# New token layout, straight-line engine orders for the front part, 95 expert tiles, and TensorE products of constants in waits

### What is the reference?

```python
x = x + L0_attn(layernorm(x), ...)      # conv, q/k/v, gates, scan over tokens, group norms, Wo
x = x + L0_xattn(ctx, ctx, layernorm(x), ssm_kernel, D, 8)
x = x + L0_ffn(layernorm(x), router_w, w_gate, w_up, w_down)

# xattn, 16 heads of 8 rows; its rows are the tokens of x
kv = einsum('bhil,bhjl->bijhl', k, v)
out = causal_convolution(kv, ssm_kernel) + kv * D
out = einsum('bijhl,bhil->bjhl', out, q)

# ffn
top_w, top_i = top_k(softmax(x @ router_w.T), 4)
out = sum over the four: (silu(x @ wg.T) * (x @ wu.T)) @ wd.T * weight
```

### What does the change do?

- The tokens of a sequence are stored in another order: x goes in with the tokens as (row of a head, head) instead of (head, row), and the result is turned back. ScalarE writes the transposed input into the old order for the attention part, and the attention output and its gate into the new one. The products of the cross attention are laid out so that their sums can be transposed where they lie; the copy to `cv` is gone.
- The loops of the front part become functions, one for each stage, called in a written order on each engine: an own order for the first and the last groups, and one loop for groups 6 and 7 in between. Stages of a group lie closer together (the scatter is five steps behind and no longer six). The first column of `gam` is cleared once and no longer in each step.
- 95 tiles are run and no longer 96.
- `keep_clock` multiplies constants into a PSUM bank that nothing reads: 16 products before the last group's sums are transposed, 8 before its expert rows are, and 20 before the first tile.
- At the end, five of the sixteen sequences are summed by TensorE in PSUM and copied out by ScalarE.

```diff
+ON_PE = (1, 4, 7, 10, 13)
...
-        yq = YB[:, 0:PAIRS].rearrange("p (n q) -> p n q", q=NQ)
-        y_heads = YB[:, 0:PAIRS].rearrange("p (n h q) -> p n h q", h=XH, q=NC * G)
+        yq = YB[:, 0:PAIRS].rearrange("p (n q h) -> p n q h", q=NC * G, h=XH)
+        y_heads = YB[:, 0:PAIRS].rearrange("p (n q h) -> p n h q", h=XH, q=NC * G)
...
-        prod = prod_f[:, :].rearrange("p (n q) -> p n q", q=NQ)
+        prod = prod_f[:, :].rearrange("p (q n h) -> p n q h", q=NC * G, h=XH)
...
+        sums = [bank[:, at:at + C] for bank in (pA, pB, pC) for at in (0, 512)]
...
# GpSimd
+            context_pairs_a(0)
+            input_factors(0)
+            context_pairs_b(0)
+            input_factors(1)
+            input_factors(2)
+            input_factors(3)
+            query_factors(0)
...
+            for i in range(6, NG):
+                input_factors(i)
+                expert_factors(i - 4)
+                query_factors(i - 3)
+                context_pairs_a(i - 2)
+                context_pairs_b(i - 2)
+                scatter_a(i - 5)
+                scatter_b(i - 5)
+                scatter_c(i - 5)
+                scatter_d(i - 5)
...
+            expert_factors(NG - 2)
+            query_factors(NG - 1)
+            scatter_a(NG - 3)
+            scatter_b(NG - 3)
+            scatter_c(NG - 3)
+            scatter_d(NG - 3)
+            expert_factors(NG - 1)
+            scatter_a(NG - 2)
...
+            scatter_a(NG - 1)
...
# TensorE
+            def keep_clock(n):
+
+                for _ in range(n):
+                    nc.tensor.matmul(pY[:, 0, 0:2 * P], ident, CST[:, 0:2, :], start=True, stop=True)
...
+            def sums_T(g):
+                if g == NG - 1:
+                    y_out.done(pe, g, 8)
+                    keep_clock(16)
+                redd.done(pe, g, 3)
+                oT_out.done(pe, g + 1)
+                for b in range(G):
+                    for c in range(NC):
+                        at = (c * G + b) * XD * P
+                        last = nc.tensor.transpose(as_tok(pT)[:, b, c * P:(c + 1) * P], prod_f[:, at:at + P], ident)
+                last.then_inc(y2_tr.sem, 1)
+
+            def expert_T(g):
+                if g == NG - 1:
+                    keep_clock(8)
+                h_ready.done(pe, g)
+                transposed(hn, pT, h_tr)
...
+            toeplitz_0(NG - 1)
+            toeplitz_1(NG - 1)
+            rank_chosen(NG - 3)
+            o_T(NG - 1)
+            toeplitz_2(NG - 1)
+            toeplitz_3(NG - 1)
+            toeplitz_4(NG - 1)
+            sums_T(NG - 2)
+            toeplitz_5(NG - 1)
+            project_o(NG - 1)
+            toeplitz_6(NG - 1)
+            toeplitz_7(NG - 1)
+            expert_T(NG - 2)
+            logits_of(NG - 2)
+            query_T(NG - 1)
+            rank_chosen(NG - 2)
+            sums_T(NG - 1)
+            expert_T(NG - 1)
+            logits_of(NG - 1)
+            rank_chosen(NG - 1)
...
+            keep_clock(20)
             pe.wait_ge(gu_in, 32)
             pe.wait_ge(high_in, 48)
             pe.wait_ge(gathered[0], 16)
...
-            down(NTILE - 1, NB - 1, owner_of(NB - 1))
+            down(NTILE - 2, NB - 2, owner_of(NB - 2))
+
+            for j, n in enumerate(ON_PE):
+                pe.wait_ge(z_in[n], 16)
+                for k in range(TOPK):
+                    nc.tensor.matmul(sums[j], ident, z_rows[n][:, k * C:(k + 1) * C], start=(k == 0), stop=False)
+                nc.tensor.matmul(sums[j], ident, X2[:, n, :], start=False, stop=True).then_inc(comb_mm, 1)
...
# ScalarE
+            def input_out(g):
+                xn_tr.done(act, g)
+                if first(g):
+                    act.wait_ge(const_in[0], 16 * 2)
+                for c in range(NC):
+                    nc.scalar.activation(xnT[:, c, :, KC - 1:].rearrange("p b (h j) -> p b h j", j=XD),
+                                         as_chan(pV)[:, c, :].rearrange("p (b j h) -> p b h j", b=G, j=XD),
+                                         ACT.Copy).then_inc(xnT_ready.sem, 1)
...
+            for j, n in enumerate(ON_PE):
+                act.wait_ge(comb_mm, j + 1)
+                nc.scalar.activation(X2[:, n, :], sums[j], ACT.Copy).then_inc(comb_out, 1)
...
# VectorE
             def sum_products(g, step):
-                n = NQ * XD * XD >> (step + 1)
+                n = XD * P >> (step + 1)
                 if step:
                     redd.done(dve, g, step)
-                nc.vector.tensor_tensor(prod_f[:, 0:n], prod_f[:, 0:n], prod_f[:, n:2 * n], ALU.add).then_inc(redd.sem, 1)
-
-            def sum_rows():
-                n = NQ * XD
-                a_, b_ = (prod_f[:, k * n:(k + 1) * n].rearrange("p (j h q) -> p j h q", j=XD, h=XH) for k in range(2))
-                nc.vector.tensor_tensor(cv.rearrange("p (q h j) -> p j h q", q=NC * G, h=XH), a_, b_, ALU.add)\
-                    .then_inc(cv_ready.sem, 1)
+                parts = prod_f[:, :].rearrange("p (q x) -> p q x", q=NC * G)
+                nc.vector.tensor_tensor(parts[:, :, 0:n], parts[:, :, 0:n], parts[:, :, n:2 * n], ALU.add).then_inc(redd.sem, 1)
...
+            add_attention(NG - 1)
+            query_stats(NG - 1)
+            sum_ranks(NG - 3)
+            places(NG - 3)
+            weight_sum(NG - 3)
+            count_chosen(NG - 3)
+            weights_to_rows(NG - 3)
+            count_on(NG - 3)
+            find_four(NG - 2)
+            choose(NG - 2)
+            one_hot(NG - 2)
+            products_c(NG - 1)
+            products_a(NG - 1)
+            products_b(NG - 1)
+            products_d(NG - 1)
+            add_products(NG - 1)
+            add_rows(NG - 1)
+            weight_sum(NG - 2)
+            pick_ranks(NG - 2)
+            add_conv(NG - 1)
+            expert_stats(NG - 1)
...
             for n in range(B):
+                if n in ON_PE:
+                    continue
                 dve.wait_ge(z_in[n], 16)
...
-        "x": a["x"], "ctx_t": ctx_t, "w_qk": chunked(np.concatenate([wq, wk], axis=1)), "w_v": chunked(wv),
+        "x": a["x"].reshape(B, XH, XD, C).transpose(0, 2, 1, 3).reshape(B, T, C), "ctx_t": ctx_t, "w_qk": chunked(np.concatenate([wq, wk], axis=1)), "w_v": chunked(wv),
...
-    return r.results[0]["out_0"]
+    return r.results[0]["out_0"].reshape(B, XD, XH, C).transpose(0, 2, 1, 3).reshape(B, T, C)
```

More of the change, by code:

```diff
@@ L65, in first, with on_dve @@
     return isinstance(g, int) and g == 0
+def on_dve(n):
+    return n - sum(m < n for m in ON_PE)
 def pair_offset(s):
@@ L156, in program @@
         PART3 = taken[0]
-        qT, cv, hn, hT = (high(G * C) for _ in range(4))
+        qT, hn, hT = (high(G * C) for _ in range(3))
         PART4 = taken[0]
@@ L443, in _ @@
         def _(pool):
-            for s in (*factor, gam_ready, pairs):
+            for s in (*factor, pairs):
                 pool.sem_inc(s.sem, s.per)
@@ L449, in _, with pairs_of @@
                 pool.memset(rows_[:, :, WEIGHT + 1:], 0.0).then_inc(half_set, 1)
-            pool.wait_ge(half_set, 4)
+            pool.memset(gam, 0.0).then_inc(half_set, 1)
+            pool.wait_ge(half_set, 5)
+            def pairs_of(first, last):
+                for s in range(first, last):
+                    n, off = XD - s, pair_offset(s)
+                    nc.gpsimd.tensor_tensor(kvp[:, :, off:off + n], ctxm[:, :, 0:n], ctxm[:, :, s:XD],
+                                            ALU.mult).then_inc(pairs.sem, 1)
             def norm_factors(g, i):
@@ L699, in _, with input_T, project_k @@
-            for i in range(NG + 6):
-                body(i)
+            def input_T(g):
+                ig_ready.done(pe, g - 1)
+                xn_ready.done(pe, g)
+                if first(g):
+                    pe.wait_ge(const_in[0], 16 * 2)
+                transposed(xn, pV, xn_tr)
+            def project_k(g):
+                xnT_ready.done(pe, g)
+                if first(g):
+                    pe.wait_ge(const_in[1], 16 * 2)
+                by_token(pK, feature, WQK[:, :, C:2 * C], k_mm)
@@ new lines, in convolve @@
+            def convolve(g):
+                if first(g):
+                    pe.wait_ge(taps_set, 1)
+                if first(g):
+                    pe.wait_ge(half_set, 5)
+                for c in range(NC):
+                    for j in range(KC):
+                        last = nc.tensor.matmul(as_chan(pT)[:, c, :].rearrange("p (b t) -> p b t", b=G), TAPS[:, c, j, :],
+                                                xnT[:, c, :, j:j + T], start=(j == 0), stop=(j == KC - 1))
+                last.then_inc(conv_mm.sem, 1)
@@ new lines, in memory_weighted @@
+            def memory_weighted(g):
+                x1_ready.done(pe, g - 1)
+                memsq.done(pe, g)
+                if first(g):
+                    pe.wait_ge(cw_ready, 1)
+                for b in range(G):
+                    for c in range(NC):
```

(416 more changed lines are left out.)

1164 lines of the change are left out of this document (719 added, 445 removed).

### What did one profiled run look like?

How to read it: one execution, slowest core, us unless ns; L and a number is a source line. 1 busy time by engine, 2 the same in 40 slices (tenths; PEclk the granted TensorE clock), 3 DMA queues, 4 the chain that set the end, 5 groups by cost and what they waited for, 6 DMA issues and landing times.

```text
span 524.1 us, 9835 instructions
## 1 busy us (share of the span) xinstructions
PE 415.6 (79%) x2459; PEld 365.9 (70%) x2460; DVE 367.5 (70%) x997; ACT 262.7 (50%) x555; POOL 274.4 (52%) x336
## 2 busy tenths in 40 slices
PE   1997989999979979998685040999999999999300
PEld 0786979898878968887584030888888888888200
DVE  3287499999997987999896831355555555555398
ACT  2548585887868867797544020434343434333000
POOL 2051062636575783758885674265556465666400
PEclk9999999999998989999858555899999999999855
DMA  8966400000110100201013956654444454440298
GB/s 302 358 191 253 209 22 1 21 1 1 43 65 20 55 33 22 86 21 65 21 68 124 360 178 205 178 176 140 145 149 144 138 151 142 149 125 2 76 408 317
DMA packets 36180, 67.70 MB, mean 129 GB/s; under 512 B 6563, under 2 KB 27184, under 8 KB 35376
## 3 DMA queue, kind: packets, MB, share of 16 engines
q1 hardware_dynamic: 28464, 49.93, 28.8%
q0 software_dynamic: 7680, 17.33, 9.2%
HBM read 43.37 MB, written 28.05 MB: 136 GB/s over the span
## 4 chain that ended last, share of the span: by engine, by line
PE 38%; DVE 25%; POOL 15%; issue 12%; ACT 6%; DMA 2%; POOLq 1%; DVEq 0%; SPq 0%; ACTq 0%
PE pB L727 11%; POOL xs_scratch L488 7%; PE pC L740 5%; POOL z_scratch L502 5%; DVE WGU L1283 3%; PE pC L660 3%; DVE prod L973 3%; PE pA L539 3%; DVE prod L984 3%; PE pA L719 3%; DVE prod L976 2%; PE pY L547 2%; PE pA L531 2%; ACT WGU L809 2%; PE pB L531 2%
## 5 line engine op out<-in xcount | busy, mean ns | idle before, releaser
L502 POOL DMA_INDIRECT z_scratch<-YB,scol x96 | 94.4, 983 | 76.4 <-issue 52.5
L727 PE MATMUL pB<-WGU,YB 128*128 x384 | 100.6, 385 | 0.0
L727 PEld LDWEIGHTS pB<-WGU,YB 128*128 128x128 f32 x384 | 73.9, 193 | 10.3 <-issue 0.2
L925 ACT ACTIVATE YB<-pB 128x128 f32<-128x128 f32 x96 | 26.7, 278 | 90.3 <-PE pB L727 90.3
L1258 DVE COPY YB<-pY 128x128 f32<-128x128 f32 x96 | 28.0, 292 | 59.7 <-PE pY L735 59.5
L547 PE MATMUL pY<-YB,TOEP 128*128 128x144 f32 x256 | 60.7, 321 | 2.8 <-ACT YB L801 2.8
L740 PE MATMUL pC<-WDN,YB 128*128 x192 | 57.9, 384 | 0.0
L488 POOL DMA_INDIRECT xs_scratch<-WGU,place x32 | 45.2, 1412 | 10.8 <-issue 10.5
L478 POOL TENSOR_TENSOR YB<-ctx_f 128x512 f32<-128x512 f32 (+3 forms) x64 | 50.5, 823 | 0.3 <-issue 0.3
L488 POOL DMA_INDIRECT xs_scratch<-PAY,place x32 | 43.9, 1373 | 10.7 <-issue 10.4
L919 ACT ACTIVATE YB<-pA 128x256 f32<-128x256 f32 x96 | 36.9, 385 | 18.4 <-PE pA L719 18.3
(11 more groups left out here) (168 smaller groups left out, 991.6 us busy)
## 6 DMA issues: line engine op xcount, KB each, us to landing
WGU<-z_scratch SPq DMA_DIRECT2D x16, 512.0 KB, 10.0
YB<-xs_scratch SPq DMA_DIRECT2D x48, 136.0 KB, 2.1
prod<-xs_scratch SPq DMA_DIRECT2D x48, 136.0 KB, 2.1
WGU<-in_w_gu SPq DMA_DIRECT2D x1, 4870.0 KB, 15.7
xs_scratch<-zeros SPq DMA_DIRECT2D x1, 4352.0 KB, 22.4
WDN<-in_w_dn SPq DMA_DIRECT2D x1, 4096.0 KB, 15.7
X<-in_x SPq DMA_DIRECT2D x8, 256.0 KB, 2.9
ctx_f<-in_ctx_t SPq DMA_DIRECT2D x8, 256.0 KB, 2.6
```

The lines of the kernel that those rows point to most:

```text
L502: pool.indirect_dma_start(out=z_dram, out_offset=bass.IndirectOffsetOnAxis(scol[:, u:u + 1], 0), in_=res[u % NR], in_offset=None, bounds_c ...
L727: last = nc.tensor.matmul(pB[:, (u % 2) * 512:(u % 2) * 512 + 2 * INNER], xgT[u % 2][:, k * P:(k + 1) * P], WGU_E[:, bass.ds(e * NC + k, 1 ...
```

### How long did it take before?

| | us |
|---|---|
| median of three runs | 525.45 |
| the profiled execution, its own time | 526.22 |
| its span | 524.1 |
| TensorE busy | 415.6 (79%) |
| VectorE busy | 367.5 (70%) |
| ScalarE busy | 262.7 (50%) |
| GpSimd busy | 274.4 (52%) |

### Did it help?

Run time went down by 1.6%.

| | us |
|---|---|
| before, median of four runs | 524.93 (522.3 to 525.79) |
| with the change, median of four runs | 515.83 (515.59 to 516.95) |
| ratio, 95% interval | 0.984 (0.980 to 0.988) |
| span of the profiled execution, before and after | 524.1, 513.7 |

The changed kernel is 9 us faster. The prediction had 498 us, range 482 to 514: the direction was right, the size was three times too large.

A forecast was written before the change was run, and what follows sets the result against it. The prediction took TensorE and VectorE together to bound the front part's groups; 18 (drain) + 4 (other groups) + 2 (clock) + 1.6 (tile) + 2 (final sums) = 27.6 us, taking 525.45 to about 498 us, range 482 to 514.

The forecast's parts named there:

- 4 us there and on the first groups: Front part: besides the drain's gain, 4 us from the groups before the last and the first two.
- 18 us from the drain: Last convolution to transposes of the last group's sums: packing late stages between earlier ones cuts 70.6 us to about 52.
- The work of the steady groups as their floor: Front loop: TensorE busy 29.56 and VectorE 28.32 of 30 us, work almost unchanged, so only a few microseconds gained.
- 2 us from the clock of the first tiles: First tiles: constants on TensorE raise the clock; four products take 1.84 us instead of 0.86; about 2 us gained.
- 1.6 us for one tile less: Tile loop: running one tile fewer saves one tile period, 1.6 us.
- 2 us from splitting the final sums: End: moving five of sixteen sums from VectorE to TensorE saves about 2 us before transfers set the pace.
- Nothing from the sixteen scatters behind the last sums: Path from the last sums' transposes to the first expert tile, 31.7 us with sixteen GpSimd scatters: no gain taken.
- The named risk, a slow start on GpSimd and ScalarE's strided writes: Every group: GpSimd's context pairs before factors and ScalarE's strided writes each stall TensorE 1 to 2 us; 533 us; slower 0.04.

### Why was the prediction wrong in size?

The forecast was 498 us from 525.45, 27.6 us of gain; measured were 9.1 us, 515.83 from 524.93. The main cause of the measured gain is one small piece of the change: the kernel before, with the first column of `gam` cleared once and GpSimd's wait for it gone from every group, took 515.62 us, as much as the whole change. On top of that, the rest of the change, new orders, layout, 95 tiles, constants on TensorE, split sums, comes to nothing in sum: against that run it gains 3.4 us in the drain (from the last group's convolution to the first gather of a tile) and 1.6 in the tiles, and loses 3.3 up to the fifth group's convolution, 1.7 in the three steady groups behind it (up to the eighth group's convolution) and 0.4 at the end. No run has the rest without the cleared column, so what it would give alone is not shown.

- *A wait on GpSimd that was not in the sum.* The prediction said that a steady group is bound by TensorE and VectorE, both over 28 of 30 us busy, and put 4 us there and on the first groups. It read this from a stretch ahead of the first scatters. In the three steady groups with scatters the period was 31 to 34 us, and in two of them the chain went through GpSimd's whole list of scatters: clearing a column had to wait for ScalarE's sigmoids, eight scatters stood behind it, and the next normalization factors behind those. The page of the profile showed the scatters' line with 7% of the chain, about two thirds of it in these groups and a third behind the last convolution. Without the wait, the three groups took 90.5 us in place of 98.9; with the whole change 92.2. The Trainium skill (Perfetto Trace Analysis, Identifying the Most-Contended Engine) says to work on the engine with the highest occupancy first. In the first of these groups that was VectorE, busy 32.33 of 33.65 us; the gain came from a wait on GpSimd, busy 24.89.
- *18 us from the drain.* This step failed. It took the lag from the last convolution to the transposes of the last sums down from 70.6 us (70.7 from the convolution's first product) to 52, by about 50 us of TensorE's work at full clock. That work was estimated about right (TensorE was busy 53.6 us there, with 16 products of constants), but it does not set the lag: VectorE was busy 62.4 of the 70.7 us before, and the change leaves it 60.6 of 66.9. With that much of one engine's work between the two events, 52 us could not be had. The lag fell by 3.8 us. Taking 1.2 us of VectorE's work out of each group shortened the lag by 1.2 us (66.9 to 65.7); taking 0.7 us from TensorE's left it at 66.9. With both taken out it was 66.5; these are single traces, so VectorE's work is not shown to be all of it, and what holds the other 6 us is open.
- *The work of the steady groups as their floor.* In the changed kernel neither engine's work alone is that. With 1.2 us less for VectorE, with 0.7 us less for TensorE, and with both, a group took 30.93, 30.87 and 30.90 us where it takes 30.87. In the full kernel the chain runs through VectorE's list; with part of that list left out it runs around a ring of waits over TensorE, ScalarE and VectorE of the same length. No run shortened a link of the ring.
- *2 us from the clock of the first tiles.* From the first gather to the end of the last scatter the kernel took 168.60 us before and 166.77 after. One tile period of 1.63 us explains all but 0.2. In about 12 us from the first gather the granted clock is now 1.00 in place of 0.64, but the chain there goes from one gather's issue to the next, 0.8 us apart, until 321.55 us: the faster products wait.
- *1.6 us for one tile less.* Right: the tile period is 1.63 us, and the tiles gave 1.83.
- *2 us from splitting the final sums.* Nothing came: the stretch behind the last scatter took 31.50 us before and 31.56 after, and with all sums back on VectorE the kernel took 516.45 us, its end 30.36 us behind the first load (30.29 when split). The prediction had named the DMA share of 0.94 itself, and still gave the split 2 us.
- *Nothing from the sixteen scatters behind the last sums.* Right: from the transposes of the last sums to the first gather it was 27.8 us before and 28.1 after.
- *The named risk, a slow start on GpSimd and ScalarE's strided writes.* The forecast for it was 533 us, which is eight groups at 1 us (at 2 us it would be 541); a part of it came. The first context pairs now stand ahead of the first factors, and the first normalization starts at 13.92 us in place of 9.52; the fifth convolution starts 3.3 us later than in the kernel whose only change is the cleared column, which fits; no run put that order back alone. Evicting a Toeplitz result takes 674 ns in place of 417. What that costs in time is open: writing it densely and having VectorE read it in strides instead made the kernel slower still, 540.81 us.

### What carries over to other kernels?

Before a large reordering is priced, follow the chain through one whole steady step of the stage that repeats and ask of every in-order engine on it what stands ahead of the work that others wait for: here the wait of a four-column clear ahead of eight scatters was worth as much as the whole change. A busy share of 95% does not say what an engine's work is worth: take some off and see whether the period moves, for here another limit of the same length stood behind it. And a lag can only shrink to the sum of the busiest engine's work that stays in it, so add up every engine's, not that of the one the change is about.

### What did the runs show of the hardware?

- VectorE's product of two float32 operands with 512 columns took 683 ns where the operand from `YB` is read densely, and 1086 ns where it is read with a step of four elements (16 bytes). ScalarE's write of 288 columns took 417 ns in runs of eight elements, and 674 ns with a step of sixteen. The Trainium skill (SBUF — State Buffer, Door 1: The DMA port swizzle) puts such a penalty on each access that goes to another 16-byte line; both pairs of times agree in direction.
- With products of constants ahead of the first tile, the granted clock was 1.00 over the tile loop; without them, behind 11.68 us in which TensorE sat idle, it was 0.64 in the 12 us from the first gather and 0.97 over the loop. The higher clock bought 0.2 us there at most. No run took out the constants alone.
